# Packing the four softmax stages of a graph kernel into two steps, so that each group is summed five steps after its products instead of six

## The chip, the cores and the metric

The kernel runs on one core of one Trainium2 chip. The metric is device time in microseconds (us) of one execution, as the median of several runs. The engines are TensorE (PE, matrix products; PEld, its weight loads), VectorE (DVE), ScalarE (ACT), GpSimd (POOL, which issues the indirect DMAs here) and SyncE (SP, which issues the other DMAs).

## The reference, cut to what matters

Two layers of a graph network over 50,000 nodes and 25,000 edges, 128 features, in float32. Edges are sorted by their end node `dst`.

```python
h = jnp.maximum(_layernorm(x, axis=-1), 0.0)
x = x + _L0_gnn_ref(h, edge_attr_128, src, dst, ...)
h = jnp.maximum(_layernorm(x, axis=-1), 0.0)
x = x + _L1_gnn_ref(h, edge_index, edge_attr_128, ...)

# _L0_gnn_ref: attention over the edges that end in the same node
e = jax.nn.leaky_relu(s_src[src] + s_dst[dst] + s_rel)
m = jax.ops.segment_max(e, dst, num_segments=n)
ex = jnp.exp(e - m[dst])
denom = jax.ops.segment_sum(ex, dst, num_segments=n)
alpha = ex / denom[dst]
msg = alpha[:, None] * (h[src] + rh)
agg = jax.ops.segment_sum(msg, dst, num_segments=n)
h_out = jnp.where(deg[:, None] > 0, agg + h @ loop_w, h)

# _L1_gnn_ref: softplus filters of the edge attributes, a product with h[src], a segment_sum
```

## The kernel before, in words

**Phases.** The first phase (to about 660 us) computes the first layer, the second the other. The change touches the first phase only. The second starts when every row that the first stores for the edges has landed.

**Groups and steps.** Edges are cut into 197 tiles of 127, and four tiles make a group (`GE` = 50 groups, the last with one tile). Nodes are cut into 49 blocks of 1024 rows. The first phase is one loop over steps, written out once for each engine; all engines run the same step numbers -1 to `END` - 1, each in its own fixed order of instructions, and wait for one another by semaphores only. In step c group c is transposed, multiplied and copied into a slot of the ring `mg` (products of `MGS` groups are held), and so is a block of nodes (in all but two of the steps from -1 to 48).

**Softmax.** Three groups make a batch (`BATCH` = 3), so the last group of a batch has c = 2, 5, 8, ... The softmax of a batch has four stages, each a transposition on TensorE into the PSUM tile `XB` and then work on VectorE:
- stage 0: scores of 12 tiles turned to rows, added, leaky relu, first scan (5 VectorE instructions, L1259 to L1268)
- stage 1: one short scan over the tiles' maxima (L1271)
- stage 2: scans forward and backward, maximum, difference (5 instructions, L1275 to L1282); ScalarE then takes the exponential (L967)
- stage 3: the exponentials are turned back to a column, `excol` (L1285)

Every engine has two places for them in a step: `softmax_mid`, early, and `softmax_late`, near its end. `XB` is shared with the matmuls `distances` (L727 to L730), which come after `softmax_mid` on TensorE and first wait until VectorE has read the stage's tile (`softmax_read`). `mark_side` (L1247) on VectorE reads what they leave.

**Sums.** When the exponentials of a batch are there, `select` (L1304) builds for each group the matrices `sel`, one step ahead of its sum. In the group's sum step TensorE does four products in series (`sum_tile`, L791), and after each ScalarE carries one row on to the next tile (`carry`, L958). In the step after that VectorE takes the denominators (`weights`, L1318; this is its first work of a step), inverts them, takes the shares (`take_shares`, L1338) and finishes the rows (`finish_x1`, L1346). TensorE's `counts` (L739) and first sum of a step wait for the shares of that same step. `sum_step` is the table that fixes the step of each sum: four steps after the last group of a batch for the batch's first group, then one by one.

**The node blocks.** `node_half` (L712) multiplies half a block, `combine` (L1218) adds it to the rows: `combine(c, 0)` at the end of VectorE's step c, `combine(c-1, 1)` early in step c. The block is then stored twice by SyncE, and the next block for that slot is loaded only when the stores have landed; `node_stats` (L1185) waits for the load.

**The drain.** Past step 49 there are no new groups, only sums in arrears: before the change the last are at steps 53 (group 47), 54 (48) and 55 (49, one tile). At the end of step 53 VectorE also works out the indices of the second phase's gathers and splits a bias (17 instructions, L1364 to L1394).

**Sources.** GpSimd gathers source rows into `xs`, a ring of `XS` slots; it waits until ScalarE has normalized what was in the slot (`normalize_src`, L911).

Of the kernel before, what the change touches and what calls it, by code (L numbers as in the profile page):

```python
# [19 lines left out]
LT = NT + 2 * ET  # L20
HT = 100
BATCH = 3
MGS = 7
INDEX_LAG = 2
ACT_DST = 2
XS = 3
LEAD = 11
RING = 12
EPS = 1e-5
# [15 lines left out]
def gnn_kernel(nc, x, src, dst, ea, w, w_r, att_w, loop_w, fc1_w, w1, b1, w2, b2, out):  # L45
# [25 lines left out]
    sum_step = {}  # L71
    for gs in batches:
        for i, g in enumerate(gs):
            sum_step[g] = max(gs[-1] + 4 + i, sum_step.get(g - 1, 0) + 1)
    summed_at = {s: g for g, s in sum_step.items()}
    END = max(summed_at) + 2

# [22 lines left out]
    with ctx:  # L100
# [91 lines left out]

        xs = sa("xs", [P, XS, ET, D])
        eab = sa("eab", [P, 2, ET, D])
# [431 lines left out]
        def _(pe):  # L626
# [136 lines left out]

            def softmax_mid(c):

                for stage, ago in ((1, 2), (3, 3)):
                    if c - ago in lasts:
                        wait(pe, s_side, min(c - INDEX_LAG, GE))
                        softmax(lasts[c - ago], stage)

            def softmax_late(c):

                for stage, ago in ((0, 1), (2, 2)):
                    if c - ago in lasts:
                        wait(pe, s_side, min(c + 1 - INDEX_LAG, GE))
                        softmax(lasts[c - ago], stage)

            def softmax_read(c):

                return max([12 * lasts[c - ago] + n for ago, n in ((2, 6), (3, 12)) if c - ago in lasts], default=0)  # L780

            lasts = {gs[-1]: b for b, gs in enumerate(batches)}

# [99 lines left out]
        def _(act):  # L883
# [11 lines left out]
            def normalize_nodes(c, half):  # L895
                if c in node_at:
                    b, g = c % 2, node_at[c]
                    act.wait_ge(s_newt, 5 * (c - FIRST + 1))
                    wait(act, s_tp, turned(node_steps[g - 1], 3 + half) if g else 0)
                    for t in range(4 * half, 4 * half + 4):  # L900
                        act.activation(nnorm[:, t, :], xn[:, g % 4, t, :], ACT.Identity,  # L901
                                       bias=nmr[:, b, t:t + 1], scale=rstd[:, b, t:t + 1]).then_inc(s_nn, 1)
# [38 lines left out]
            def evict_pair(g, r):  # L941
                lo = 2 * (r // 2)
                if not 0 <= g < GE or lo >= nt(g):
                    return
                n = min(2, nt(g) - lo)
                act.wait_ge(s_mg, products(g, r))
                wait(act, s_xo, g + 1 - MGS)
                at = lo + (ET if r % 2 == 0 else 0)
                act.copy(mg[:, g % MGS, at:at + n, :].rearrange("p t d -> p (t d)"), PB[r % 2][:, 0:n * DX]).then_inc(s_mge, 1)  # L949

# [9 lines left out]
            lasts = {gs[-1]: b for b, gs in enumerate(batches)}  # L960

            def softmax(c):
                if c - 3 in lasts:
                    b = lasts[c - 3]
                    R = tiles_to(batches[b][-1] + 1) - tiles_to(batches[b][0])
                    act.wait_ge(s_sd, 12 * b + 11)
                    act.activation(ex[0:R, :], zsum[0:R, :], ACT.Exp).then_inc(s_sa, 1)  # L967
# [4 lines left out]
            guess_rstd(FIRST + 1, FIRST, s_mom, s_lnv, s_guess, *part(FIRST + 1))  # L972
            for c in range(FIRST, END):
                gc = summed_at.get(c)
                softmax(c)
                evict(c, 0)
                evict(c, 1)
                carry(gc, 0)
                evict(c, 2)
                evict(c, 3)  # L980
                evict_pair(c, 0)
                normalize_src(c + 1)
                carry(gc, 1)
                evict_pair(c, 1)
                normalize_dst(c + 1)
                carry(gc, 2)
                evict_pair(c, 2)
                normalize_nodes(c + 1, 0)
                evict(c, 4)
                carry(gc, 3)  # L990
                evict_pair(c, 3)
                normalize_nodes(c + 1, 1)
                if c + 2 < SETS:
                    guess_rstd(c + 2, FIRST, s_mom, s_lnv, s_guess, *part(c + 2))
# [46 lines left out]
        def _(dve):  # L1041
# [207 lines left out]
            lasts = {gs[-1]: b for b, gs in enumerate(batches)}  # L1249
# [35 lines left out]
                    v.tensor_copy(excol[:, t0:t1], XB[:, 0:R]).then_inc(s_sd, 1)  # L1285

            def softmax_mid(c):
                for stage, ago in ((1, 2), (3, 3)):
                    if c - ago in lasts:
                        softmax(lasts[c - ago], stage)  # L1290

            def softmax_late(c):
                for stage, ago in ((0, 1), (2, 2)):
                    if c - ago in lasts:
                        softmax(lasts[c - ago], stage)

            def select(g):
                if g is not None:
                    dve.wait_ge(dr_in, 16 * (g + 1))
                    dve.wait_ge(s_sd, 12 * (batch_of[g] + 1))  # L1300
                    wait(dve, s_sum, tiles_to(g - 1))
                    for j in range(nt(g)):
                        k = tiles_to(g) + j
                        v.tensor_scalar(sel[:, g % 2, j, :], drow[:, j * P:(j + 1) * P], dcol[:, k:k + 1], excol[:, k:k + 1],  # L1304
                                        ALU.is_equal, ALU.mult).then_inc(s_sel, 1)
# [102 lines left out]
            for c in range(FIRST, END):  # L1408
                before, after = summed_at.get(c - 1), summed_at.get(c + 1)
                weights(before)  # L1410
                if c == GE + INDEX_LAG + 1:
                    read_counts()

                def between(k):
                    (lambda: take_scores(c - 1), lambda: mark_ahead(c - INDEX_LAG, 0), lambda: mark_ahead(c - INDEX_LAG, 1),
                     lambda: set_ones(c - 1))[k]()

                invert(before)
                take_shares(before)
                if c + 1 < SETS:  # L1420
                    newton(c + 1, FIRST, s_guess, s_newt, *part(c + 1), between)
                else:
                    for k in range(4):
                        between(k)
                finish_x1(before)
                normalize(c + 1)
                combine(c - 1, 1)
                softmax_mid(c)
                src_stats(c + 2)
                dst_stats(c + 2)  # L1430
                node_stats(c + 2)
                step_moments(c + 2)
                mark_side(c - INDEX_LAG)
                select(after)
                combine(c, 0)
                softmax_late(c)
                if c == 0:
                    step_tables()
                    row_tables()
                    assert ran[0] == 33  # L1440
                if c == GE + INDEX_LAG + 1:
                    find_x1_rows()
                    split_bias()
# [105 lines left out]
```

## Time and profile before

| what | value |
|---|---|
| median of 3 runs | 1183.18 us (1181.19 to 1189.02) |
| the profiled execution, its own time | 1179.88 us |
| its span, first to last instruction | 1178.1 us |
| mean granted TensorE clock | 0.884 |
| VectorE busy, whole span | 910.0 us (77%) |

The profile is of one execution, whose own time is 3.3 us under the median of the runs. Busy shares over the whole span mix two phases with different limits, so the stretches of 50 us and the order in time say more than the page's totals. In a row of the order in time, the number in brackets is the idle time ahead of the instruction and what ended it.

### The profile page before, as it was taken

How to read it: one execution, taken by the hardware profiler on the slowest of the kernel's cores; microseconds unless marked ns; L12 is line 12 of the kernel's file. 1: busy time of each engine (PE TensorE's matmuls, PEld its weight loads, DVE VectorE, ACT ScalarE, POOL GpSimd, SP SyncE). 2: the span in 40 equal slices, each digit the busy share in tenths (PEclk: the TensorE clock that was granted, in tenths of full speed). 3: DMA queues.
4: the chain of work that ended last, by engine and by line, in shares of the span. 5: the costliest groups of instructions: out<-in, count | busy, mean ns of one | idle time of the engine just before them, and what ended most of it. 6: DMA issues, size and time to landing. Idle time of an engine off the chain costs nothing. (4 is left out here: it accounts for less than half of the span.)

```text
span 1178.1 us, 21451 instructions
## 1 busy us (share of the span) xinstructions
PE 814.9 (69%) x5377; PEld 675.7 (57%) x5377; DVE 910.0 (77%) x3801; ACT 791.1 (67%) x2095; POOL 765.0 (65%) x810
## 2 busy tenths in 40 slices
PE   3688787788878788878875377766666665767620
PEld 2577776777767677767763155545555444555520
DVE  6788999999999999999977498886666665666720
ACT  2899889798888898978961277775555555555520
POOL 6777756566666666656300377777777777777774
PEclk9999989999998999999995599998888888787865
DMA  5588888787878788888751233333332233223210
GB/s 162 191 272 261 270 252 267 249 284 251 276 231 274 236 271 267 252 277 256 263 176 62 81 105 102 100 101 85 88 86 82 79 86 88 85 86 86 67 41 28
DMA packets 138728, 199.56 MB, mean 169 GB/s; under 512 B 23890, under 2 KB 94679, under 8 KB 138608
## 3 DMA queue, kind: packets, MB, share of 16 engines
q1 hardware_dynamic: 113392, 149.31, 39.3%
q0 software_dynamic: 25216, 48.88, 14.6%
q8 instruction: 47, 0.77, 0.3%
q14 instruction: 73, 0.60, 0.2%
HBM read 110.50 MB, written 90.42 MB: 171 GB/s over the span
## 5 line engine op out<-in xcount | busy, mean ns | idle before, releaser
L607 POOL DMA_INDIRECT x1s<-x_rows,gx x197 | 191.1, 970 | 148.6 <-DMA x_rows<-xdst 88.9
L577 POOL DMA_INDIRECT xs<-in_x,gsrc x197 | 187.4, 951 | 132.9 <-ACT snorm L911 80.5
L614 POOL DMA_INDIRECT out_x<-xdst,sidx x197 | 194.6, 988 | 60.0 <-issue 60.0
L583 POOL DMA_INDIRECT xdst<-in_x,gdst x197 | 188.8, 959 | 60.0 <-issue 60.0
L901 ACT ACTIVATE nnorm<-xn,nmr,rstd 128x128 f32<-128x128 f32 x392 | 161.1, 482 | 4.4 <-DVE nmr L1177 4.4
L712 PE MATMUL bank<-src_w,hT 128*128 128x128 f32 x784 | 112.3, 288 | 71.6 <-DVE xn L1218 68.3
L864 PE MATMUL bank<-msg,same 128*128 128x128 f32 x394 | 92.8, 322 | 83.4 <-ACT msg L1022 79.0
L864 PEld LDWEIGHTS bank<-msg,same 128*128 128x128 f32 x394 | 69.6, 219 | 135.0 <-issue 133.2
L712 PEld LDWEIGHTS bank<-src_w,hT 128*128 128x128 f32 x784 | 99.4, 199 | 79.8 <-issue 55.6
L939 ACT ACTIVATE hT<-bank 128x512 f32<-128x512 f32 (+1 forms) x198 | 111.7, 584 | 34.1 <-PE bank L666 29.9
L1450 DVE BATCH_NORM_STATS2 stats<-x1s 128x6 f32<-128x128 f32 x197 | 42.9, 280 | 114.8 <-DMA x1s<-x_rows,gx 114.8
L791 PE MATMUL bank<-mg,sel 128*128 128x129 f32 x394 | 90.0, 313 | 14.4 <-DVE mg L1338 9.4
L891 ACT ACTIVATE ln_v<-var,eps_col 128x4 f32<-128x4 f32 (+2 forms) x101 | 29.8, 295 | 90.0 <-DVE var L1156 90.0
L1185 DVE BATCH_NORM_STATS2 stats<-xn 128x6 f32<-128x128 f32 x392 | 79.7, 273 | 11.6 <-DMA xn<-in_x 11.5
L958 ACT COPY mg<-bank 1x129 f32<-1x129 f32 x196 | 48.5, 248 | 57.9 <-PE bank L791 56.1
L1022 ACT COPY msg<-bank 1x128 f32<-1x128 f32 x196 | 48.3, 246 | 52.8 <-DVE msg L1474 29.0
L911 ACT ACTIVATE snorm<-xs,nmr,rstd 128x128 f32<-128x128 f32 x197 | 81.4, 490 | 2.4 <-DVE nmr L1177 2.4
L854 PE MATMUL bank<-w_t,act 128*128 128x128 f32 x394 | 80.4, 368 | 0.0
L703 PE MATMUL bank<-src_w,hT 128*128 128x129 f32 x394 | 76.9, 277 | 3.1 <-ACT mg L949 3.1
L791 PEld LDWEIGHTS bank<-mg,sel 128*128 128x128 f32 x394 | 65.8, 209 | 19.1 <-issue 15.4
L704 PE MATMUL bank<-rel_w,eaT 128*128 128x129 f32 x394 | 76.4, 276 | 0.0
L844 PE MATMUL bank<-eaT,w_t 128*128 128x512 f32 (+1 forms) x100 | 69.6, 789 | 7.6 <-DMA eaT<-edge_attr_transposed 4.5
(197 smaller groups left out, 2286.7 us busy)
## 6 DMA issues: line engine op xcount, KB each, us to landing
xn<-in_x SPq DMA_DIRECT2D x49, 512.0 KB
x_rows<-xn SPq DMA_DIRECT2D x49, 512.0 KB
out_x<-xn SPq DMA_DIRECT2D x49, 512.0 KB
edge_attr_transposed<-eaT SPq DMA_DIRECT2D x49, 256.0 KB, 5.4
drow<-mirrored_dst SPq DMA_DIRECT2D x98, 128.0 KB, 3.3
x_rows<-xdst SPq DMA_DIRECT2D x49, 256.0 KB
eaT<-edge_attr_transposed SPq DMA_DIRECT2D x49, 256.0 KB
eab<-in_edge_attr SPq DMA_DIRECT2D x48, 256.0 KB
```

The lines of the kernel that those rows point to most:

```text
L577: pool.indirect_dma_start(xs[:, b, t, :], None, x, bass.IndirectOffsetOnAxis(gsrc[:, k:k + 1], 0)).then_inc(got_src[b], 16)
L583: pool.indirect_dma_start(xdst[:, k, :], None, x, bass.IndirectOffsetOnAxis(gdst[:, k:k + 1], 0)).then_inc(got_dst[b], 16)
L607: pool.indirect_dma_start(x1s[:, r, t, :], None, x1_rows, bass.IndirectOffsetOnAxis(gx1[:, k:k + 1], 0)).then_inc(got_x1[r], 16)
L614: pool.indirect_dma_start(out, bass.IndirectOffsetOnAxis(sidx[:, k:k + 1], 0), xdst[:, k, :], None, bounds_check=N - 1, oob_is_err=False). ...
L712: last = pe.matmul(NB[:, t * D:(t + 1) * D], hT[:, 2 + half, t * P:(t + 1) * P], src_w[:, 0:D], start=True, stop=True)
L791: pe.matmul(sums_at(j), sel[:, g % 2, j, :], mg[:, g % MGS, j, :], start=True, stop=True).then_inc(s_sum, 1)
L854: last = pe.matmul(FB2[:, t * D:(t + 1) * D], act1[:, g % 2, t * P:(t + 1) * P], w2_t[:, :], start=False, stop=t == n - 1)
L864: pe.matmul(sums1_at(g, j), same[:, g % 2, j, :], msg[:, g % 3, j, :], start=True, stop=True).then_inc(s_sum1, 1)
L901: act.activation(nnorm[:, t, :], xn[:, g % 4, t, :], ACT.Identity, bias=nmr[:, b, t:t + 1], scale=rstd[:, b, t:t + 1]).then_inc(s_nn, 1)
L911: act.activation(snorm[:, t, :], xs[:, g % XS, t, :], ACT.Identity, bias=nmr[:, b, i:i + 1], scale=rstd[:, b, i:i + 1]).then_inc(s_ns, 1)
L939: act.activation(to, TB[(turned(g, i) - 1) % 2][:, 0:n], ACT.Copy if i == 2 else ACT.Relu).then_inc(s_te, 1)
L1185: v.bn_stats(stats[:, c % 2, t, :], xn[:, g % 4, t, :]).then_inc(s_stat, 1)
```

## The change

The softmax stages move: stage 0 from the late place of the first step after a batch to its middle place, stage 1 from the middle of the second step to the late place of the first, stage 2 from late to middle of the second, stage 3 from the middle of the third to the late place of the second. The sums follow one step sooner (`gs[-1] + 3`), and so `END` falls from 57 to 56. On VectorE `select` now stands behind `combine(c, 0)` and the late stage, where it stood ahead of both. On ScalarE the exponential moves from the start of the third step to the end of the second, behind the last copy of products. Six groups of products are held for seven, and there are four slots of source rows for three.

```diff
-MGS = 7
+MGS = 6
...
-XS = 3
+XS = 4
...
-            sum_step[g] = max(gs[-1] + 4 + i, sum_step.get(g - 1, 0) + 1)
+            sum_step[g] = max(gs[-1] + 3 + i, sum_step.get(g - 1, 0) + 1)
...
             def softmax_mid(c):
 
-                for stage, ago in ((1, 2), (3, 3)):
+                for stage, ago in ((0, 1), (2, 2)):
...
             def softmax_late(c):
 
-                for stage, ago in ((0, 1), (2, 2)):
+                for stage, ago in ((1, 1), (3, 2)):
...
             def softmax_read(c):
 
-                return max([12 * lasts[c - ago] + n for ago, n in ((2, 6), (3, 12)) if c - ago in lasts], default=0)
+                return max([12 * lasts[c - ago] + n for ago, n in ((1, 3), (2, 7), (3, 12)) if c - ago in lasts], default=0)
...
             def softmax(c):
-                if c - 3 in lasts:
-                    b = lasts[c - 3]
+                if c - 2 in lasts:
+                    b = lasts[c - 2]
...
             for c in range(FIRST, END):
                 gc = summed_at.get(c)
-                softmax(c)
                 evict(c, 0)
...
                 evict_pair(c, 3)
+                softmax(c)
                 normalize_nodes(c + 1, 1)
...
                 mark_side(c - INDEX_LAG)
-                select(after)
                 combine(c, 0)
                 softmax_late(c)
+                select(after)
```

The lists below give instructions in their order, with the tile written, the tiles read and the count; `xn` is node rows, `bank` a PSUM bank. VectorE at the end of the second step after a batch and the start of the next, before:

```order
L1247 TENSOR_SCALAR side<-bank,low,high 128x512
L1304 TENSOR_SCALAR sel<-drow,dcol,excol 128x128 x4
L1218 SCALAR_TENSOR_TENSOR xn<-bank,xn 128x512
L1275 COPY zl<-bank 12x1
L1277 SCALAR_TENSOR_TENSOR fwd<-fresh,zl 12x128
L1278 SCALAR_TENSOR_TENSOR bwd<-fresh,zl 12x128
L1280 TENSOR_TENSOR fwd<-fwd,bwd 12x128
L1282 TENSOR_TENSOR zsum<-zl,fwd 12x128
L1318 TENSOR_SCALAR den<-bank 128x2 x2
```

The same place in the changed kernel:

```order
L1247 TENSOR_SCALAR side<-bank,low,high 128x512
L1218 SCALAR_TENSOR_TENSOR xn<-bank,xn 128x512
L1285 COPY excol<-bank 128x12
L1304 TENSOR_SCALAR sel<-drow,dcol,excol 128x128 x4
L1318 TENSOR_SCALAR den<-bank 128x2 x2
```

Stage 2 has gone to the middle of this step, stage 3 (L1285) has come from the next step, and `select` comes last. ScalarE where the exponential stood, before (the start of the third step):

```order
L901 ACTIVATE nnorm<-xn,nmr,rstd 128x128 x4
L891 ACTIVATE ln_v<-var,eps_col 128x16
L893 ACTIVATE guess<-ln_v 128x16
L967 ACTIVATE ex<-zsum 12x128
L939 ACTIVATE hT<-bank 128x512 x2
L958 COPY mg<-bank 1x129
```

And where it stands now, near the end of the second step:

```order
L958 COPY mg<-bank 1x129
L949 COPY mg<-bank 128x258
L967 ACTIVATE ex<-zsum 12x128
L901 ACTIVATE nnorm<-xn,nmr,rstd 128x128 x4
L891 ACTIVATE ln_v<-var,eps_col 128x16
L893 ACTIVATE guess<-ln_v 128x16
```

It moved from behind four normalizations and two small functions to ahead of them, behind the last carry and the last copy of products. VectorE in the drain from the end of the index work to the last rows of the phase, before:

```order
L1394 CAST bias_bf<-bias_rows 3x512
L1318 TENSOR_SCALAR den<-bank 128x2 x2
L1329 RECIPROCAL rden<-den 128x4
L1338 SCALAR_TENSOR_TENSOR mg<-bank,rden,mg 128x128 x4
L1346 SCALAR_TENSOR_TENSOR xdst<-mg,xdst 128x512
L1304 TENSOR_SCALAR sel<-drow,dcol,excol 128x128
L1318 TENSOR_SCALAR den<-bank 128x2 x2
L1329 RECIPROCAL rden<-den 128x4
L1338 SCALAR_TENSOR_TENSOR mg<-bank,rden,mg 128x128 x4
L1346 SCALAR_TENSOR_TENSOR xdst<-mg,xdst 128x512
L1318 TENSOR_SCALAR den<-bank 128x1
```

Now:

```order
L1394 CAST bias_bf<-bias_rows 3x512
L1318 TENSOR_SCALAR den<-bank 128x2 x2
L1329 RECIPROCAL rden<-den 128x4
L1338 SCALAR_TENSOR_TENSOR mg<-bank,rden,mg 128x128 x4
L1346 SCALAR_TENSOR_TENSOR xdst<-mg,xdst 128x512
L1318 TENSOR_SCALAR den<-bank 128x1
```

One full group of shares and a selection no longer stand behind the index work.

## Rows read from the trace of the kernel before

**Rows 1.** The page, busy time of each engine and its share of the span.

```profile
PE 814.9 (69%) x5377; PEld 675.7 (57%) x5377; DVE 910.0 (77%) x3801; ACT 791.1 (67%) x2095; POOL 765.0 (65%) x810
```

**Rows 2.** Stretches of 50 us: PE, PEld, DVE, ACT, POOL busy; clock; DMA share; GB/s.

```profile
300.00:350.00 50.00, 38.80 (x311) 34.83 (x312) 47.74 (x222) 41.47 (x120) 33.56 (x36) 0.97 0.79 247
...
600.00:650.00 50.00, 28.29 (x156) 20.53 (x154) 36.33 (x135) 12.38 (x44) 0.00 (x0) 0.68 0.30 103
```

**Rows 3.** What VectorE waited for from 100 to 550 us: total, times, longest.

```profile
DVE stats L1185 <- DMA xn<-in_x: 10.3, 9, 2.3
DVE xn L1218 <- PE bank L712: 1.7, 3, 1.1
```

**Rows 4.** VectorE in order of time, step 26: start, duration, tiles.

```profile
337.00 1.13 DVE L1338 SCALAR_TENSOR_TENSOR mg<-bank,rden,mg 128x128 f32<-128x128 f32 x4
...
340.34 0.68 DVE L1218 SCALAR_TENSOR_TENSOR xn<-bank,xn 128x512 f32<-128x512 f32 x1
...
344.82 0.80 DVE L1247 TENSOR_SCALAR side<-bank,low,high 128x512 bf16<-128x512 f32 x1
...
345.55 1.10 DVE L1304 TENSOR_SCALAR sel<-drow,dcol,excol 128x128 f32<-128x128 uint16 x4
...
346.57 0.68 DVE L1218 SCALAR_TENSOR_TENSOR xn<-bank,xn 128x512 f32<-128x512 f32 x1
```

**Rows 5.** TensorE in order of time, steps 25 and 26.

```profile
332.78 0.17 PE L758 MATMUL bank<-ident,mrow 1*12 1x1 f32 x1
...
341.44 0.38 PE L727 MATMUL bank<-ahead,steps 102*128 102x512 bf16 x1
...
344.31 1.06 PE L712 MATMUL bank<-src_w,hT 128*128 128x128 f32 x8
```

**Rows 6.** ScalarE in order of time, step 26.

```profile
336.65 0.31 ACT L967 ACTIVATE ex<-zsum 12x128 f32<-12x128 f32 x1 [0.82 <-DVE zsum L1282]
...
338.90 0.26 ACT L958 COPY mg<-bank 1x129 f32<-1x129 f32 x1 [0.89 <-PE bank L791]
...
346.22 0.36 ACT L949 COPY mg<-bank 128x258 f32<-128x258 f32 x1
```

**Rows 7.** VectorE, softmax stage 0 (first two rows) and stage 2.

```profile
322.54 0.27 DVE L1259 COPY zraw<-bank 12x128 f32<-12x128 f32 x1
...
323.54 0.41 DVE L1268 TENSOR_TENSOR_SCAN fwd<-fresh,zl 12x128 f32<-12x128 f32 x1
...
335.09 0.14 DVE L1275 COPY zl<-bank 12x1 f32<-12x1 f32 x1
...
336.34 0.28 DVE L1282 TENSOR_TENSOR zsum<-zl,fwd 12x128 f32<-12x128 f32 x1
```

**Rows 8.** VectorE, first row of steps 5 and 6, before any sums.

```profile
87.80 0.18 DVE L1164 TENSOR_TENSOR newt<-guess 128x16 f32<-128x16 f32 x1 [0.68 <-ACT guess L893]
...
98.00 0.18 DVE L1164 TENSOR_TENSOR newt<-guess 128x16 f32<-128x16 f32 x1 [1.47 <-ACT guess L893]
```

**Rows 9.** VectorE in the drain: steps 52, 54, 55, 56 begin; index work begins at 644.31.

```profile
634.26 0.21 DVE L1318 TENSOR_SCALAR den<-bank 128x2 f32<-128x2 f32 x2
...
644.31 0.26 DVE L1364 TENSOR_SCALAR fin_k<-fin_y 128x197 int32<-128x197 int32 x1
...
650.13 0.22 DVE L1318 TENSOR_SCALAR den<-bank 128x2 f32<-128x2 f32 x2
...
656.53 0.22 DVE L1318 TENSOR_SCALAR den<-bank 128x2 f32<-128x2 f32 x2 [3.81 <-ACT mg L958]
...
659.08 0.16 DVE L1318 TENSOR_SCALAR den<-bank 128x1 f32<-128x1 f32 x1 [0.23 <-PE bank L791]
```

**Rows 10.** ScalarE in step 51, last carry.

```profile
632.71 0.26 ACT L958 COPY mg<-bank 1x129 f32<-1x129 f32 x1 [0.91 <-PE bank L791]
```

**Rows 11.** What VectorE waited for from 600 to 662 us.

```profile
DVE side L1247 <- PE bank L730: 6.5, 4, 2.5
```

**Rows 12.** What GpSimd waited for from 100 to 550 us.

```profile
POOL xs L577 <- ACT snorm L911: 77.5, 35, 4.9
```

More of the change, by code:

```diff
@@ L1287, in softmax_mid @@
             def softmax_mid(c):
-                for stage, ago in ((1, 2), (3, 3)):
+                for stage, ago in ((0, 1), (2, 2)):
                     if c - ago in lasts:
@@ L1292, in softmax_late @@
             def softmax_late(c):
-                for stage, ago in ((0, 1), (2, 2)):
+                for stage, ago in ((1, 1), (3, 2)):
                     if c - ago in lasts:
```

## The prediction, made before the changed kernel ran

> **What bounds the kernel now.** The page's first part [rows 1] gives VectorE 77% of the span, but that is a mean over two phases. The stretches of 50 us [rows 2] tell them apart: in the body of the first phase VectorE is busy for 47.74 us of 50, ScalarE for 41.47, TensorE for 38.80 and GpSimd for 33.56. From 600 to 650 us, in the drain, VectorE is busy for 36.33 and ScalarE for 12.38: there a chain with waits is the limit, not an engine. After that the second phase runs from GpSimd's queue, and nothing of it changes; it only starts sooner or later. So two questions are left: does the body keep VectorE as full as now, and how long is the drain? What VectorE waits for in 450 us of the body is little [rows 3]: 10.3 us for loads of node blocks in 9 waits, and 1.7 us for TensorE's half product. A shorter way from products to sums is worth nothing there by itself, since VectorE does the same instructions in another order.
>
> **How a step hangs together.** I count from the end of the shares, since TensorE's first sum, and through it ScalarE's first carry, waits for them. In step 26 that is 337.00 + 1.13 = 338.13 us [rows 4]. From there, `mark_side` ends at 344.82 + 0.80, which is +7.49; TensorE's first half product at 344.31 + 1.06, +7.24 [rows 5]; ScalarE's last copy of products at 346.22 + 0.36, +8.45 [rows 6]. In this kernel's body those three offsets say who will wait when instructions change places.
>
> **The end of the drain: gain.** Before, the first work of step 54 stands at 650.13, of step 55 at 656.53 (after 3.81 us of waiting for the last carry of group 48), of step 56 at 659.08 [rows 9]. The sum of group 48 is made after the index work, with VectorE idle. In the changed order it is made in step 53, when VectorE has index work from 644.31 to 650.13 to do; four sums in series took 656.53 - 650.13 = 6.40 us with their shares and all of that goes. The last selection in step 53 is of one tile for four, three quarters of the 1.10 us of a selection [rows 4], 0.8 us less. Together -7.2 us. Without the index work as cover the 6.40 would stay.
>
> **The rest of the drain: loss.** In step 51 stage 3 now has ScalarE's exponential behind its last carry, which ends at 632.71 + 0.26 = 632.97 [rows 10]. Add the exponential at 0.31 [rows 6], the transposition at about 0.2 (a smaller one took 0.17 [rows 5]), the copy at about 0.15 and the selection at 1.10, and some 0.2 for passing on, and step 52 begins at 634.9 where it began at 634.26 [rows 9]: +0.7 us. In steps 47 to 50 VectorE waited for TensorE ahead of `mark_side`, 6.5 us in 4 waits in the drain [rows 11], so TensorE is late there, and `select`, which used to fill time ahead of `combine`, does not any more. Between 0 and 1.1 for each of the four, 4.4 in all; I take 0.9, since stage 0 or 2, now in the middle, fills as much in three of them. Drain in all: -7.2 + 0.7 + 0.9 = -5.6 us.
>
> **The ramp: loss.** The work is not less, it is one step sooner. Sums start at step 5 for 6, so by any later step of the body VectorE has done one group's selection (1.10), shares (1.13), denominators and inverses (about 0.4) and finish (about 0.7) more: 3.3 us. Steps 5 and 6 begin with waits of 0.68 and 1.47 us for ScalarE's guess [rows 8], so part falls into idle time, but ScalarE itself gets four carries of about 0.25 there. The ends are 3.3 - 2.15 = 1.2 and 3.3; I take +1.7, near the lower, because both waits lie just where the work comes in.
>
> **`combine` without its cover: loss.** `combine(c, 0)` waits for TensorE's half product. Now it follows `mark_side` at once; `select`, 1.10 us, stood between. In the two steps after a batch the middle stage (1.4 us of stage 0 or 2, from 322.54 to 323.54 + 0.41 and from 335.09 to 336.34 + 0.28 [rows 7]) delays `mark_side` well past the product. In the third step of each batch there is no stage at all: `mark_side` ends at about +7.4, the product at +7.24 [rows 4, 5], 0.2 us of margin. In steps where TensorE runs late this is a wait. At least 0; at most the whole 1.10 in each of 16, 17.6; the 1.7 us that were left with the cover [rows 3] are nearest, and I take +2.
>
> **Stage 3 behind the exponential: loss.** In the second step after a batch `mark_side` ends at 7.49 - 0.1 + 1.45 = +8.85 and `combine` at +9.5. ScalarE's exponential ends at 8.45 + 0.31 = +8.8, TensorE's transposition, which also waits for `mark_side`, at about +9.2. So there is no wait where a step is like step 26, with 0.3 us to spare. Step 22 has no node block to take statistics of, and there VectorE would be 1.6 us sooner and wait 1.2. With 0.1 for one or two others: +1.3 us. The end of the range is the slow rival below. Behind this wait stand `select` and the next step's `weights`, and TensorE's next sums wait for both.
>
> **`distances` behind stage 0.** These matmuls (from 341.44 [rows 5]) wait for the third instruction of stage 0, some 0.9 us after `combine(c-1, 1)` starts to end at 341.02, so at about 341.6 to 341.8. TensorE loses 0.3 us in one step of three; `mark_side` comes 1.4 us later there, and ScalarE's copies about 0.3. I take nothing; uncovered it would be 16 x 0.3 = 5 us.
>
> **Loads of node blocks: gain.** A block's load starts when the stores that `combine(c-1, 1)` released have landed, and `node_stats` of the next step waits for it. In two of three steps a stage of 1.4 us now lies ahead of these statistics, while waits are 10.3 / 9 = 1.1 us on average [rows 3]. If the nine waits fall evenly, 2/3 of 10.3, 6.9 us, lie in such steps. The bounds are 0 (the wait comes back because the stores also move) and -10.3; I take -4.
>
> **The rings, at nothing.** GpSimd waits 77.5 us in the body for ScalarE to free a source slot [rows 12], but in the list of VectorE's waits, of which [rows 3] shows two, none is for a source row. A fourth slot moves GpSimd's wait one group on. Six slots of products are no tighter than seven when the sums come one step sooner: the slot is reused in the same step in which its group is finished, after as before. The Trainium skill (Trainium Kernel Development and Optimization, Best Practices) says to double-buffer so that DMA overlaps with compute; taken as a promise for this fourth slot it would give back what VectorE waits for gathers, which in this trace is none, so by rule and by row the term is nothing.
>
> **Sum.** -5.6 + 1.7 + 2 + 1.3 - 4 = -4.6 us. The profiled execution took 1179.88 with a span of 1178.1; it would take 1175.3. The median of the runs lies 3.3 us over that execution, and the forecast for it is 1183.2 - 4.6 = 1178.6 us.
>
> **Rivals.** (1) *The gain is paid back in the body.* The order is as written, but the half product is late by 0.4 us more in each third step (6.4 for 2) and the loads' waits stay (0 for -4): -5.6 + 1.7 + 6.4 + 1.3 = +3.8, 1187 us. For it speaks a margin of only 0.2 us; against it that TensorE is itself released sooner by the earlier `combine`. (2) *Slower: stage 3 waits in every batch.* If ScalarE's last copy comes later against the shares than +8.8, VectorE stands idle. It decides at 0.3 us of lateness; at 1.5 us it is 1.2 in each of 16 batches, 19.2 for 1.3: -4.6 + 17.9 = +13.3, 1196.5 us. For it: ScalarE is busy for 41.47 of 50 us, and is the next bound. Against it: all of ScalarE's row hangs on the same shares. (3) *Faster: all waits for TensorE and for loads go.* `combine` comes 1.1 us sooner, so TensorE has shorter pauses, keeps its 2.4 GHz and is never late: -5.6 + 1.7 + 0.5 - 10.3 - 1.7 = -15.4, 1167.8 us. For it: the granted clock is 0.97 of full in the body [rows 2], so it does fall at times. Against it: the loads also depend on stores.
>
> By TensorE: Matmul & The Clock Gate (HAM oscillation) of the Trainium skill, waits that part bursts of matmuls bring the clock down and the next burst starts cold. By that rule rival 3 would hold; that the clock is 0.68 in the drain, where TensorE waits most, agrees with it.
>
> **How the numbers follow.** The forecast, 1174 to 1183, gets 0.60; rival 1 0.20; rival 2 0.08; rival 3 0.12. A measurement of this kernel tells about 1% (12 us) from no change, so faster by more is rival 3 (0.12), slower by more rival 2 (0.08), and 0.80 lies between. The range is 1169 to 1192: it takes in the forecast, rival 1 and the bounds of the load term, and leaves out most of rivals 2 and 3.
>
> **What would show it.** The index work is followed by shares and then by the last, one-tile shares with no wait of 3.8 us between; the last row of the phase about 4 to 6 us sooner, 7 us less from the start of step 53 on; about 1.7 us more up to the shares of step 7; waits before L1285 few in the body; waits before L1218 of 2 to 4 us in all; waits for node loads at about 6 us. I am wrong if waits before L1285 or L1218 run to 10 us and more, or if the second phase's length changes.

## The result, and the profile after

The changed kernel took 1171.62 us in the median of 4 runs (1170.71 to 1174.07), the kernel before 1185.64 (1181.19 to 1189.02): a ratio of 0.9887, 95% interval 0.9846 to 0.9929. Measured again with more runs it was 0.9893 (0.9869 to 0.9917). So it is faster by 1.1%, 12 to 14 us. The forecast was 4.6 us faster, a ratio of 0.996. The time lies in the stated range of 1169 to 1192 us, but the forecast's size lies outside the measured interval.

The page's first part and the stretches of 50 us of the changed kernel (busy times of PE, PEld, DVE, ACT, POOL, then the granted clock, DMA share, GB/s) answer to [rows 1, 2]:

```profile
PE 809.3 (69%) x5377; PEld 669.3 (57%) x5377; DVE 909.5 (78%) x3801; ACT 790.5 (68%) x2095; POOL 768.6 (66%) x810
...
300.00:350.00 50.00, 39.23 (x307) 34.86 (x308) 46.77 (x214) 40.34 (x115) 32.99 (x35) 0.93 0.76 242
...
600.00:650.00 50.00, 24.79 (x122) 17.36 (x120) 34.93 (x126) 8.20 (x32) 0.00 (x0) 0.63 0.29 98
```

VectorE has the same 3801 instructions and the same busy time (909.5 for 910.0 us). What went is idle time. Where the first phase ends shows it best: GpSimd's first gather of the second phase, in the kernel before and then in the changed one.

```profile
661.97 0.94 POOL L607 DMA_INDIRECT x1s<-x_rows,gx  x1 [88.87 <-DMA x_rows<-xdst]
```

```profile
650.15 0.95 POOL L607 DMA_INDIRECT x1s<-x_rows,gx  x1 [92.47 <-DMA x_rows<-xdst]
```

It comes 11.8 us sooner. The second phase takes 516 to 518 us in both. Step by step, from the ends of the shares (the point from which the prediction counts), over the first trace of each kernel and a second one of each taken later:

| stretch | before, two traces | changed, two traces | difference of means | predicted |
|---|---|---|---|---|
| start to step 7 | 110.5, 113.9 | 112.4, 112.9 | +0.4 (first pair +1.8) | +1.7 |
| step 7 to step 47 | 479.7, 480.1 | 473.1, 474.4 | -6.2 | -0.7 |
| step 47 to step 52 | 45.6, 47.4 | 45.7, 46.2 | -0.5 (first pair +0.1) | +1.6 |
| step 52 to the last shares | 24.0, 24.0 | 16.8, 16.8 | -7.2 | -7.2 |

The end of the drain is as worked out, and so is the ramp in the first pair. The body was mis-sized. What VectorE waited for in the changed kernel, from 100 to 550 us, as [rows 3]:

```profile
DVE stats L1185 <- DMA xn<-in_x: 3.0, 2, 1.8
DVE excol L1285 <- PE bank L761: 2.2, 2, 1.1
DVE xn L1218 <- PE bank L712: 0.9, 3, 0.3
```

Waits for node loads fell from 10.3 to 3.0 us. There were also small waits before that my sum had left alone. These are from 110 to 600 us in the kernel before, first trace:

```profile
DVE stats L1185 <- DMA xn<-in_x: 9.3, 8, 2.3
DVE xn L1218 <- PE bank L712: 2.8, 4, 1.1
DVE newt L1164 <- ACT guess L893: 1.1, 4, 0.4
DVE sel L1304 <- DMA drow<-mirrored_dst: 1.0, 1, 1.0
DVE den L1318 <- ACT mg L958: 0.6, 2, 0.3
```

The last three are not in the changed kernel's list at all. Now the order in time on VectorE, step 26, as [rows 4]:

```profile
345.65 0.81 DVE L1247 TENSOR_SCALAR side<-bank,low,high 128x512 bf16<-128x512 f32 x1
346.37 0.68 DVE L1218 SCALAR_TENSOR_TENSOR xn<-bank,xn 128x512 f32<-128x512 f32 x1
346.97 1.20 DVE L1304 TENSOR_SCALAR sel<-drow,dcol,excol 128x128 f32<-128x128 uint16 x4
...
348.47 1.13 DVE L1338 SCALAR_TENSOR_TENSOR mg<-bank,rden,mg 128x128 f32<-128x128 f32 x4
```

The combination follows `mark_side` with no wait and ends 2.55 us ahead of the end of the next shares (348.47 + 1.13 - 347.05), where before it was 1.5. In the second step after a batch (step 28) the exponentials' copy also comes without a wait, as forecast:

```profile
369.69 0.81 DVE L1247 TENSOR_SCALAR side<-bank,low,high 128x512 bf16<-128x512 f32 x1
370.41 0.68 DVE L1218 SCALAR_TENSOR_TENSOR xn<-bank,xn 128x512 f32<-128x512 f32 x1
371.01 0.16 DVE L1285 COPY excol<-bank 128x12 f32<-128x12 f32 x1
371.26 1.12 DVE L1304 TENSOR_SCALAR sel<-drow,dcol,excol 128x128 f32<-128x128 uint16 x4
```

And the drain, as [rows 9]:

```profile
628.44 0.16 DVE L1285 COPY excol<-bank 128x5 f32<-128x5 f32 x1 [2.36 <-PE bank L761]
...
638.88 0.26 DVE L1364 TENSOR_SCALAR fin_k<-fin_y 128x197 int32<-128x197 int32 x1
...
644.71 0.23 DVE L1318 TENSOR_SCALAR den<-bank 128x2 f32<-128x2 f32 x2
...
647.27 0.16 DVE L1318 TENSOR_SCALAR den<-bank 128x1 f32<-128x1 f32 x1 [0.23 <-PE bank L791]
```

The sum of group 48 is made under the index work: the denominators at 644.71 have no wait, where they had one of 3.81 us before. In step 51 the copy of exponentials waits 2.36 us; the exponential ahead of it stands behind ScalarE's last carry.

### The profile page after: what moved, and what is told of

Read it like the earlier page. It is cut to its first block and busy times, and to the rows that moved or that the text cites. A ratio compares the mean times of both kernels' runs of the same rounds, so it can differ in the third digit from the quotient of the medians.

```text
span 1167.8 us, 21472 instructions
## 1 busy us (share of the span) xinstructions
PE 809.3 (69%) x5377; PEld 669.3 (57%) x5377; DVE 909.5 (78%) x3801; ACT 790.5 (68%) x2095; POOL 768.6 (66%) x810
## 5 line engine op out<-in xcount | busy, mean ns | idle before, releaser
L583 POOL DMA_INDIRECT xdst<-in_x,gdst x197 | 191.5, 972 | 60.0 <-issue 60.0
L791 PE MATMUL bank<-mg,sel 128*128 128x129 f32 x394 | 87.1, 305 | 10.4 <-DVE mg L1338 6.5
L854 PEld LDWEIGHTS bank<-w_t,act 128*128 128x128 f32 x394 | 69.2, 264 | 15.5 <-issue 14.8
L1011 ACT ACTIVATE soft<-bank,cap_col 128x512 f32<-128x512 f32 (+1 forms) x50 | 34.1, 681 | 61.0 <-PE bank L854 61.0
```

Source lines behind the costliest of these rows:

```text
L583: pool.indirect_dma_start(xdst[:, k, :], None, x, bass.IndirectOffsetOnAxis(gdst[:, k:k + 1], 0)).then_inc(got_dst[b], 16)
L791: pe.matmul(sums_at(j), sel[:, g % 2, j, :], mg[:, g % MGS, j, :], start=True, stop=True).then_inc(s_sum, 1)
L854: last = pe.matmul(FB2[:, t * D:(t + 1) * D], act1[:, g % 2, t * P:(t + 1) * P], w2_t[:, :], start=False, stop=t == n - 1)
```

## The experiments

Ratios are to the kernel before, run on the same chip, with 95% intervals. "Body" is from the shares of step 7 to those of step 47.

| kernel | ratio | body, us | load waits, 110 to 600 us | first gather |
|---|---|---|---|---|
| before (two traces) | 1 | 479.7, 480.1 | 9.3, 8.0 | 662.0, 667.5 |
| changed (two traces) | 0.9893 (0.9869 to 0.9917) | 473.1, 474.4 | 3.0, 2.7 | 650.2, 652.5 |
| `xs3` | 0.9878 (0.9855 to 0.9900) | 476.6 | 3.5 | 654.8 |
| `packed_late_sums` | 0.9954 (0.9933 to 0.9975) | 472.0 | 3.2 | 657.2 |
| `stats_first` | 1.0007 (0.9986 to 1.0027) | 487.6 | 13.8 | 668.8 |
| `b_combine_first` | 1.0227 (1.0206 to 1.0249) | 502.7 | none | 691.8 |
| `fill_pause` | 0.9976 (0.9951 to 1.0000) | 476.0 | 7.6 | 660.9 |
| `combine_last` | 1.0422 (1.0398 to 1.0446) | 532.1 | none | 717.8 |
| `exp_early` | 0.9881 (0.9860 to 0.9902) | 473.9 | 3.4 | 652.8 |
| `exp_bias` | 0.9856 (0.9824 to 0.9888) | 474.1 | 4.3 | 651.4 |
| `five_slots` | 0.9808 (0.9777 to 0.9840) | 468.9 | none | 645.0 |

### Is it firm? The changed kernel and the kernel before once more

> The changed kernel once more, unaltered, to see how firm its traces are. Theory 1 (a stage of 1.4 us now lies ahead of the node statistics in two steps of three, so their waits for node loads stay short): waits for node loads from 110 to 600 us again at 2 to 5 us in total, where the kernel before had 9.3, and the first gather of the second phase at 650 us give or take 2, where it was 661.97. Theory 3 (chance of one execution): load waits anywhere from 3 to 9 us and the first gather up to 656. The ratio to before should come out between 0.987 and 0.992: the traces of one execution each differ by 10.3 us, the medians by 14.

> The kernel before once more, unaltered, for a second trace of it. Four kernels with the packed stages had 2.7 to 3.5 us of waits for node loads from 110 to 600 us; the one trace of the kernel before had 9.3. If the order within the step is the cause, this trace has 7 to 12 us again and the first gather of the second phase at 660 to 665 us. If it was one unlucky execution, 3 to 5 us and a first gather at 655 to 658.

Load waits were 2.7 us in the changed kernel and 8.0 in the kernel before, so the fall is no chance of one execution. The first gather of the second trace of before, at 667.5, is 2.5 us past what was expected: it lost 3.3 us more ahead of step 7 than the first, and 1.8 from step 47 to 52. Its one run, 1185.33 us, lies within the spread of the others. VectorE's waits from 110 to 600 us in it:

```profile
DVE stats L1185 <- DMA xn<-in_x: 8.0, 6, 2.6
DVE xn L1218 <- PE bank L712: 2.2, 5, 1.1
DVE newt L1164 <- ACT guess L893: 1.5, 3, 0.6
```

Where the load waits lie says more than their total. In the kernel before, 7.2 of 9.3 us (first trace) and 7.4 of 8.0 us (second) lay in the two steps of each three in which a stage of 1.4 us now stands ahead of the node statistics. In the changed kernel 0 of 3.0 and 0.5 of 2.7 us lie there; in the third step, which gained no stage, they went from 2.1 and 0.6 to 3.0 and 2.2 us. In the next two kernels, which have the stages packed too, 2.4 of 3.5 and 1.9 of 3.2 us lie in the two steps.

### The fourth source slot

```diff
-XS = 4
+XS = 3
```

> The changed kernel with three source slots as before, all else as changed. Theory 1: nothing of note changes, load waits from 110 to 600 us at 2 to 5 us, first gather of the second phase within 1.5 us of that of the changed kernel in the same call. Theory 2 (the fourth slot lets the gathers run ahead and leaves the load of a node block more of the DMA engines' time when it is urgent): load waits return to about 9 us and the first gather comes some 6 us later, 656.

Load waits stay at 3.5 us and the ratio is within the interval of the changed kernel's. The first gather, at 654.8, is 2.4 us and 4.7 us later than in its two traces, more than the 1.5 expected, but that trace is of the slowest of the six runs (1173.47 us), and the median, 1170.23 us for 1171.21, shows no loss. The fourth slot is worth nothing that can be measured, and theory 2 falls.

### Stages packed, sums as late as before

```diff
-            sum_step[g] = max(gs[-1] + 3 + i, sum_step.get(g - 1, 0) + 1)
+            sum_step[g] = max(gs[-1] + 4 + i, sum_step.get(g - 1, 0) + 1)
```

With seven groups of products and three source slots. This leaves only the order within the step changed.

> The stages packed into two steps as in the change, but the sums six steps behind as before (seven groups of products, three source slots), so that only the order within a step differs from the kernel before. Theory 1: the body gains as the change did, load waits 2 to 5 us; the ramp costs nothing (shares of step 7 end at 110.5, not 112.4) and the drain gains nothing (over 6 us from step 54 to 55), so the first gather comes at 662 - 7 + 0.5 = 655.5, span about 1172. Theory 2 or 3: load waits about 9 us, first gather 661 to 663, span 1177 to 1179.

The body took 472.0 us, as short as in the changed kernel, and load waits were 3.2. From step 54 to step 55 there are 6.40 us again. So the change is two separate gains: the order within the step gives about 5 us in the median (0.9954), and the sums one step sooner give the rest (0.9893 or 0.9878 for 0.9954, some 7 us), nearly all in the drain. The first gather at 657.2 was expected at 655.5: step 7 came 0.9 us later than in the first trace of before and steps 47 to 52 took 2.0 us longer, where I had allowed 0.5 in all.

### Node statistics ahead of the others

```diff
                 softmax_mid(c)
+                node_stats(c + 2)
                 src_stats(c + 2)
                 dst_stats(c + 2)
-                node_stats(c + 2)
```

> The changed kernel with the node statistics ahead of the source and end-node statistics, so that they come 1.6 us sooner after the shares and nothing else moves against TensorE or ScalarE. It gives back the slack that theory 1 credits to the stages in the middle (1.4 us). Theory 1: load waits from 110 to 600 us rise from 3 us to 8 to 15, first gather at 656 to 662 where the changed kernel has 650 to 652.5, ratio to before 0.993 to 0.999. Theory 4: load waits stay under 5 us and the ratio stays at 0.989.

The slack given back makes the load waits return, and more than that:

```profile
DVE stats L1185 <- DMA xn<-in_x: 13.8, 9, 3.0
```

The whole gain goes with it (1.0007, where 0.993 to 0.999 was expected). This is theory 1 by intervention: how long after its load's release the statistics stand decides these waits. The first gather came even 7 us later than the far end of what was expected; 3 us are lost ahead of step 7. The load waits explain 11 of the 14 us by which the body grew; the other 3 are not explained.

### The combination ahead of the selection, alone

```diff
                 mark_side(c - INDEX_LAG)
-                select(after)
                 combine(c, 0)
+                select(after)
                 softmax_late(c)
```

This is in the kernel before.

> The kernel before with one exchange on VectorE: the first half combination ahead of the selection, stages and sums as before. Theory 1 (load waits shorten because a stage stands ahead of the node statistics): load waits stay at 7 to 12 us, the small waits for the guess (1.1 us in the body) and for the selection's row vanish, waits of 2 to 3 us for the half product come, ratio 0.997 to 1.002. Theory 4 (it is the earlier combination, which starts TensorE and ScalarE sooner, that keeps the body full): load waits fall to 3 us, the first gather comes at 655 us, ratio 0.993 to 0.996.

Neither theory: 2.3% slower. VectorE's waits for the half product rose from 2.8 to 33.5 us:

```profile
DVE xn L1218 <- PE bank L712: 33.5, 25, 2.1
```

TensorE, in order of time from the end of step 19 of this kernel, shows where they come from:

```profile
275.81 0.60 PE L666 MATMUL bank<-ident,dnorm 128*128 128x128 f32 x4
278.37 0.24 PE L739 MATMUL bank<-one_bf,side 128*128 128x1 bf16 x4 [1.97 <-DVE mg L1338]
...
280.37 1.07 PE L701 MATMUL bank<-dst_w,hT 128*128 128x129 f32 x4
...
286.06 1.06 PE L712 MATMUL bank<-src_w,hT 128*128 128x128 f32 x8
```

Released sooner, TensorE finishes its work ahead of the counts sooner and then pauses 1.97 us for the shares. From 279.5 on the same matmuls take 1.07 us for a group of four (L701) where they take 0.61 at full speed: that is the clock of 1.2 GHz in place of 2.4. The half product ends 8.9 us after the shares (286.06 + 1.06 - 278.23), not 7.2, and VectorE, which now has nothing between `mark_side` and the combination, waits for it. The granted clock over 110 to 600 us was 0.91, for 0.96 in the kernel before. In the kernel before, the pause is in two parts, ahead of the half product and ahead of the counts (from step 25 to 26):

```profile
335.32 1.13 PE L712 MATMUL bank<-src_w,hT 128*128 128x128 f32 x8 [2.38 <-DVE xn L1218]
...
338.27 0.24 PE L739 MATMUL bank<-one_bf,side 128*128 128x1 bf16 x4 [0.95 <-DVE mg L1338]
```

After the change it is in three parts, the first ahead of the exponentials' transposition (from step 28 to 29):

```profile
370.55 0.23 PE L761 MATMUL bank<-ident,ex 12*128 12x12 f32 x1 [1.53 <-DVE side L1247]
371.24 1.13 PE L712 MATMUL bank<-src_w,hT 128*128 128x128 f32 x8 [0.46 <-DVE xn L1218]
...
374.04 0.24 PE L739 MATMUL bank<-one_bf,side 128*128 128x1 bf16 x4 [0.80 <-DVE mg L1338]
```

### Filling the pause

Added to the kernel just described, on TensorE ahead of `counts`:

```diff
+                if edges and c > 5 and c % 3 != 0:
+                    pe.wait_ge(s_mge, products(c - 1, 3))
+                    for _ in range(6):
+                        pe.matmul(PB[1][:, 260:388], ident[:, :], ident[:, :], start=True, stop=True)
                 counts(c - INDEX_LAG - 1, shared)
```

> The kernel before with the first half combination ahead of the selection (measured 2.3% slower than before), plus six idle products of the identity on TensorE, into unused columns, where it pauses about 2 us ahead of the counts in the steps 1 and 2 of each three. They compute nothing that is read. If it is the pause, through the granted clock, that makes TensorE's half product come at 8.8 us after the shares instead of 7.2, the clock in the body returns to 0.95 or more, VectorE's waits for the half product (33.5 us from 110 to 600) fall under 8, and the kernel lands at 0.995 to 1.005 of before. If TensorE is late for another reason (ScalarE's place, the order of the waits), the added products only add to it: ratio 1.02 to 1.03, waits for the half product 30 us or more.

Six products that nobody reads win back 2.5%. The same place of TensorE in this kernel, where L804 are the added products (each float32 product shows as two records):

```profile
303.89 0.60 PE L666 MATMUL bank<-ident,dnorm 128*128 128x128 f32 x4
304.33 1.50 PE L804 MATMUL bank<-ident 128*128 128x128 f32 x12
306.46 0.24 PE L739 MATMUL bank<-one_bf,side 128*128 128x1 bf16 x4 [0.63 <-DVE mg L1342]
...
308.06 0.61 PE L701 MATMUL bank<-dst_w,hT 128*128 128x129 f32 x4
```

Busy time in the body, granted clock and DMA of the kernel before, of `b_combine_first` and of this one, each over 110 to 600 us:

```profile
110.00:600.00 490.00, 397.58 (x3158) 354.67 (x3159) 463.58 (x2069) 422.74 (x1191) 297.67 (x312) 0.96 0.81 259
```

```profile
110.00:600.00 490.00, 405.75 (x3011) 361.13 (x3012) 445.29 (x1983) 402.98 (x1132) 298.02 (x312) 0.91 0.76 250
```

```profile
110.00:600.00 490.00, 424.77 (x3514) 381.28 (x3513) 465.42 (x2085) 422.50 (x1197) 298.04 (x312) 0.99 0.80 259
```

The clock goes from 0.91 to 0.99 and VectorE's waits for the half product (L1222 in this kernel) from 33.5 to 4.7 us. The pause, through the granted clock, was the cause. TensorE: Matmul & The Clock Gate (HAM oscillation) of the Trainium skill says that waits between bursts of matmuls bring the clock down and the next burst starts cold; this pair of traces agrees in that the clock is 0.91 with the pause and 0.99 with it filled. But the burst after the pause does not start cold here: four transpositions at 278.80 still take 0.60 us, and only from 279.49 on they take 1.09.

No run fills the pauses of the changed kernel, whose clock over the same stretch was 0.97 and 0.96.

### The combination behind everything

```diff
                 mark_side(c - INDEX_LAG)
-                combine(c, 0)
                 softmax_late(c)
                 select(after)
+                combine(c, 0)
```

> The changed kernel with VectorE's first half combination behind the late stage and the selection instead of ahead of both, so that the half product has its old cover again. By my prediction's term for the lost cover, its waits (3.0 us in the body, 2.1 in the drain, of the changed kernel) fall under 1 us, while stage 3, which loses 0.6 us of combination ahead of it, waits for the exponential's transposition about 0.2 us more in each of 16 batches and 1 us more in step 22: first gather 0 to 3 us later than the changed kernel's, 650 to 653. If it is the earlier release of TensorE by the combination that kept the body full (rival 3 of the prediction), TensorE and ScalarE run late again: waits for the guess and for sums return, 3 to 6 us, first gather 653 to 657.

Far outside both, at 4.2% slower. VectorE in step 28 of this kernel:

```profile
405.01 0.81 DVE L1247 TENSOR_SCALAR side<-bank,low,high 128x512 bf16<-128x512 f32 x1
407.42 0.17 DVE L1285 COPY excol<-bank 128x12 f32<-128x12 f32 x1 [1.61 <-PE bank L761]
407.68 1.29 DVE L1304 TENSOR_SCALAR sel<-drow,dcol,excol 128x128 f32<-128x128 uint16 x4
408.71 0.68 DVE L1218 SCALAR_TENSOR_TENSOR xn<-bank,xn 128x512 f32<-128x512 f32 x1
```

And the half product on TensorE that this combination releases:

```profile
409.55 2.05 PE L712 MATMUL bank<-src_w,hT 128*128 128x128 f32 x8 [2.16 <-DVE xn L1218]
```

A ring closes through all engines. The combination releases TensorE's next half product and transpositions, these ScalarE's copies, these the exponential at the end of ScalarE's step, that the transposition, the copy, the selection and then the next combination. TensorE's work between combination and counts takes about 2.2 us at full clock (0.15 to start, then 1.13, 0.60 and 0.60 with overlaps), and here the combination ends 1.5 us ahead of the end of the shares. The clock is in this too: after the pause of 2.16 us the half product takes 2.05 us for 1.13 at full clock, and from the combination's end (409.39) to the counts (413.00) there are 3.6 us. The granted clock over 110 to 600 us was 0.88, the lowest of all kernels here. How much of the 4.2% is the short distance and how much the clock no run separates. All three idle: 22.6 us of waits before L1285, 9.3 and 6.5 for transpositions and for the guess on VectorE, and ScalarE waits 87.4 us for transpositions from 110 to 600 us:

```profile
ACT hT L939 <- PE bank L666: 87.4, 62, 3.8
```

The medians in the body of the distance from the end of the first half combination to the end of the next shares, for the first, second and third step after a batch, put the kernels side by side: 2.8, 3.0 and 1.5 us before; 2.7, 2.8 and 2.5 after the change; 3.8, 4.0 and 2.5 in `b_combine_first`; 1.5, 1.5 and 1.9 here. In `fill_pause` they are as in `b_combine_first`, and with the pause filled it is as fast as the kernel before.

### The exponential one place up, and the bias last

```diff
                 carry(gc, 2)
                 evict_pair(c, 2)
+                softmax(c)
...
                 carry(gc, 3)
                 evict_pair(c, 3)
-                softmax(c)
```

> The changed kernel with ScalarE's exponential one place up, behind the third copy of products and ahead of the node normalization, instead of behind the last carry and the last copy. If stage 3 waits for the exponential's place in ScalarE's queue, the waits before the copy of the exponentials (2.1 to 2.2 us in the body in steps 22 and 25, 3.4 in the drain in steps 49 and 51) fall to about 1 us in the body and about 2 in the drain, where the transposition still stands behind TensorE's last sum. First gather 1.5 to 3 us sooner, 648 to 650; ratio 0.986 to 0.989. If TensorE's place for the transposition sets it instead, nothing changes.

Waits before the copy of exponentials went to none in the body (about 1 expected) and from 3.4 to 2.0 us in the drain, as expected, but in the body waits for the half product rose to 5.9 us from 3.0 and 3.5. The first gather at 652.8 is not sooner, and the ratio's interval overlaps that of the changed kernel: nothing is shown of a gain in time. With the split of the bias moved as well (`split_bias()` under `if c == END - 1:`):

> The changed kernel with the exponential one place up on ScalarE (as before) and the splitting of the bias moved from the end of step 53 to the end of the last step, so that only the index work stands there. The interval from the shares of step 53 to those of step 54, 8.33 us with the bias work of 2.6 us, falls to about 6.5, the price of four sums in series; the bias is then split while VectorE waits for the second phase anyway. First gather 1.8 us sooner than without the move, 649 to 651; ratio 0.986 to 0.988.

From the shares of step 53 to those of step 54 there are 6.43 us for 8.33, as expected. The first gather at 651.4 is 1.4 us sooner than without, for 1.9 gained there, and the ratios with and without the move, 0.9856 and 0.9881, have overlapping intervals: the gain is shown in the traces, not in the times.

### A fifth slot of node rows

```diff
-XS = 4
+XS = 3
+NS = 5
...
-        xn = sa("xn", [P, 4, NT, D])
+        xn = sa("xn", [P, NS, NT, D])
```

All indices of the node ring go by `NS` for 4; a load is issued in the same step as before, but into the slot whose stores were issued a step earlier.

> As the kernel with exponential and bias moved, with three source slots again and the memory of the fourth given to a fifth slot of node rows, so that the load of a node block no longer waits for stores issued in the same step. If the wait for node loads comes from that order (store, wait for landing, load), it goes to under 0.5 us from 3.4, and SyncE's waits for stores (over 200 us) fall to a fraction; first gather 2 to 4 us sooner again, 646 to 648, ratio 0.983 to 0.986. If the loads are late because the DMA engines are full, the waits stay at 3 us and the ratio at 0.987.

VectorE's waits from 110 to 600 us in this kernel (numbers of lines are one more here):

```profile
DVE xn L1219 <- PE bank L713: 6.0, 9, 2.1
DVE side L1248 <- PE bank L731: 0.4, 1, 0.4
DVE mrow L1272 <- PE bank L756: 0.3, 1, 0.3
```

No wait for a load is left, with the DMA engines' share as before (0.81, and 0.80 in `exp_bias`), so they were not late because the engines were full. It is the order of store, landing and load in one slot. SyncE waited 213.9 us for stores ahead of its loads in `exp_bias`; here no such wait is on its list. This is the fastest kernel: 1162.41 us (1161.19 to 1163.36) for 1168.69 (1165.69 to 1170.46) of `exp_bias`. It gained more than was expected: 0.9808 for 0.983 to 0.986, and a first gather at 645.0 for 646 to 648. Of the 6.4 us at the first gather, 3.0 come ahead of step 7 and 5.2 in the body, where 4.3 us of load waits went, and 1.8 are lost from step 47 to 52; what goes beyond the load waits is not explained. The memory comes from the change: the group of products that is no longer held frees 4 KB of each partition, which is what a slot of node rows takes.

## Why the prediction was right, and where its size was wrong

- **End of the drain**, -7.2: measured -7.1 and -7.2 in the two pairs of traces. The group's sum went under the index work as said.
- **Rest of the drain**, +1.6: +0.1 in the first pair, -0.5 over both. The stage 3 part was real, a wait of 2.36 us in step 51. The lost cover of the selection was real too: waits for the half product in the drain were 2.1 us in both traces, for 1.1 and 2.1 before. Left out of the sum was that the stage in the middle fills the waits ahead of `mark_side` (1.9 us for 6.5 in the drain).
- **Ramp**, +1.7: +1.8 in the first pair. A second trace of before that started 3 us late makes the mean of both +0.4, so the term is not firm to more than 2 us.
- **Loads of node blocks**, -4: of the terms in the sum this is the one that was mis-sized most. Waits fell by 6.3 us in the first pair and 5.3 in the second, within the bound of 10.3 but not at the value taken. I had put 6.9 us into the steps that gain a stage, and then taken a good half of that. The first figure was right (7.2 and 7.4 us lay there), the halving was not: 0 and 0.5 us of it stayed. `stats_first` shows that the mechanism is as described.
- **Combination without cover**, +2: waits of 3.0 and 3.5 us for 2.8 and 2.2, so +0.2 and +1.3. The prediction saw a margin of 0.2 us and took TensorE's lateness as given. It left out that the combination's place also sets how long TensorE pauses, and so its clock. `b_combine_first` and `combine_last` show that this place is worth 2 to 4% either way. In the changed kernel the distance to the next shares is 2.5 to 2.8 us in all three steps, because the late stages became short (0.2 us for 1.4), which the prediction never weighed.
- **Stage 3 behind the exponential**, +1.3: 2.2 us, in steps 22 and 25. Step 22 was named; step 25, after the one step without a node block, was not.
- **Small waits**, not in the sum: the guess, the selection's row and the last carry, 2.7 us in the first trace, went to nothing. That the guess goes because ScalarE starts sooner is argued; that they return when the combination is last is shown (6.5 us). In the first pair the four changes of waits come to -6.3 + 0.2 + 2.2 - 2.7 = -6.6 us, which is what the body lost (479.7 to 473.1); in the second they come to -4.3 of -5.8.
- **Rings, at nothing**: right for the fourth source slot. That six groups for seven cost nothing rests on the code's order; no run changed it alone.

The case that came is, in size, the one given 0.12, faster by over 1%; but not by its mechanism, which wanted all load waits and all waits for TensorE gone. 1171.6 us lies below the 1174 to 1183 that got 0.60, and is in the range only because that was drawn wide enough to take in the bounds of the load term. Rival 3's reason, an earlier combination that keeps the clock up, holds in one order and not in the other: in the kernel before, alone, it brings the clock down from 0.96 to 0.91 (`b_combine_first`), and taken back from the changed kernel it brings it down from 0.97 to 0.88 (`combine_last`). Rival 1 (paid back) and rival 2 (stage 3 waits in every batch) did not come, though `combine_last` shows that rival 2's ring exists and where it closes.

## What to carry to other kernels

Where one engine's instruction releases another's next step, measure the time from that release to the next thing the other waits for, and compare it with the work it has in between. Here 3.8 to 4.0 us for 2.2 us of work made TensorE pause and cost 2.3%, 1.5 us cost 4.2%, and in both kernels the granted clock fell, so part of such a cost can be the clock and not the order. A ring slot that is stored and refilled in the same step waits for a landing each time; look for the byte budget of one more slot there before adding slots to a ring whose waits nobody waits for. And when a profile lists many small waits that hang on the phase between engines, a reordering moves them together, so bound them as a group.

## What the runs showed of the hardware

With pauses of about 2 us on TensorE ahead of the counts in two steps of three (1.97 us in the one shown), the mean granted clock of the body was 0.91; the kernel before stood at 0.96 with longer single pauses (2.38 us). One thing that differs is where in the step the pauses fall; whether that is what matters these traces don't settle. In `combine_last`, with pauses of 2.0 to 2.5 us ahead of the half product in two steps of three, the clock was 0.88. Idle products worth 1.50 us ahead of the counts of `b_combine_first` raised the clock to 0.99, above that of every other kernel here.
